# Graph layer 2: the per-step copies of edge columns and source indices, moved from VectorE to ScalarE

### What does this kernel compute?

```python
h = maximum(layernorm(x), 0)
xs = s @ W_up0 / 32**0.5;  xv = einsum('nmc,mk->nkc', v, W_up1) / 32**0.5   # s, v: columns of h
w  = (silu(silu(emb(weight) @ w0 + b0) @ w1 + b1) @ w2 + b2).reshape(-1, 4, 32)
ss, vv = xs[senders], xv[senders]                       # the gather of each edge's source row
Y1 = 3**0.5 * edge_vec / norm(edge_vec)
m0 = w[:, 0] * ss
m1 = w[:, 1][:, :, None] * ss[:, :, None] * Y1[:, None, :]
m2 = w[:, 2][:, :, None] * vv
m3 = w[:, 3] * einsum('emc,ec->em', vv, Y1) / 3**0.5
x  = x + (segment_sum(concat(m0, m3, m1, m2), receivers) @ W_out) / 16
```

### Which lines change?

Both copies of a step are issued by ScalarE, behind a wait on the messages of four steps before; the first four steps' copies wait for `windows_ok` and `unit_ok`. `C` is ScalarE's copy. The other branch, for inputs that do not fit the windows, stays as it was.

```diff
@@ ScalarE
             with act.If(flag == 0):
                 F = K["f1"]
+
+                def stage(j, s):
+
+                    hold(act)
+                    act.wait_ge(F["mids_ok"], steps(j, s - GSLOT))
+                    q = s % RING
+                    tiles = bass.DynSlice(j * RING + s, TPS, step=STEPS)
+                    C(st_edge[:, q, :, :], edge[:, tiles, :])
+                    C(gidx[:, q, :], edge[:, tiles, 0]).then_inc(F["staged"], 1)
+                act.wait_ge(windows_ok, 1)
+                act.wait_ge(unit_ok, PASSES + LEAD)
+                for s in range(GSLOT):
+                    stage(0, s)
                 mlp(F, 0, 1)
                 mlp(F, 0, 2)
                 act.wait_ge(added["f1"][0], 16 * ADD_LEAD)
...
                     for q in range(RING):
                         if q == 4:
                             radial(j + 1)
+                        stage(j, q + GSLOT)
                         mlp(F, j, q + 3)
@@ VectorE
-                for s in range(GSLOT):
-                    stage1("f1", 0, s)
                 near_rows1(0, 0)
...
                         dve.wait_ge(F["summed"], steps(j, q - 1))
                         dve.wait_ge(F["mids_ok"], steps(j, q))
-                        stage1("f1", j, q + GSLOT)
                         if q % 4 == 0:
```

### What does the profiler show before the change?

How to read it: one execution, slowest core, us unless ns; L and a number is a source line. 1 busy time by engine, 2 the same in 40 slices (tenths; PEclk the granted TensorE clock), 3 DMA queues, 4 the chain that set the end, 5 groups by cost and what they waited for, 6 DMA issues and landing times.

```text
span 4578.8 us, 84331 instructions
## 1 busy us (share of the span) xinstructions
PE 3279.3 (72%) x19280; PEld 2202.3 (48%) x19408; DVE 3016.8 (66%) x10939; ACT 1670.1 (36%) x3745; POOL 3123.9 (68%) x3172
## 2 busy tenths in 40 slices
PE   6965566666666666666687778777777777777777
PEld 5923334555555555555575434433433434344445
DVE  8946676767777777777775666666556666666663
ACT  1331114555555555555523222222222222222222
POOL 3017777777777777777723777777777777777773
PEclk7576657888888887877898999999999999999999
DMA  8344446666666655555566312121112121211123
GB/s 284 116 160 160 150 147 216 216 231 211 222 226 214 209 188 183 190 178 195 186 222 147 79 56 58 56 58 56 57 56 57 56 57 57 57 56 57 56 57 109
DMA packets 329784, 612.06 MB, mean 134 GB/s; under 512 B 78098, under 2 KB 185922, under 8 KB 329730
## 3 DMA queue, kind: packets, MB, share of 16 engines
q1 hardware_dynamic: 229010, 399.20, 26.5%
q0 software_dynamic: 100720, 212.29, 14.7%
HBM read 393.11 MB, written 218.09 MB: 133 GB/s over the span
## 4 chain that ended last, share of the span: by engine, by line
POOL 29%; issue 23%; PE 16%; DMA 15%; DVE 10%; ACT 3%; SPq 2%; DVEq 1%; POOLq 0%; ACTq 0%
POOL gmem L605 23%; DMA slots<-msg,sidx 11%; PE bank L1673 6%; POOL slots L690 6%; PE bank L1683 3%; PE bank L1559 3%; DMA gmem<-xtab,gidx 2%; SPq L455 2%; ACT gmem L860 1%; PE bank L1592 1%; DVE same L1259 1%; DVE same L1254 1%; ACT msg L875 1%; DVE rk L1265 1%; DMA arena<-slots 1%
## 5 line engine op out<-in xcount | busy, mean ns | idle before, releaser
L605 POOL DMA_INDIRECT gmem<-xtab,gidx x1568 | 1557.6, 993 | 631.3 <-issue 612.3
L690 POOL DMA_INDIRECT slots<-msg,sidx x1564 | 1522.7, 974 | 642.4 <-issue 435.5
L1220 DVE TENSOR_TENSOR coef_mem<-gmem,st_edge 128x384 f32<-128x384 f32 x392 | 228.5, 583 | 780.5 <-DMA gmem<-xtab,gidx 780.5
L1673 PE MATMUL bank<-arena,gmem 128*128 128x128 f32 x4000 | 636.8, 319 | 29.7 <-DVE gmem L1379 22.9
L1673 PEld LDWEIGHTS bank<-arena,gmem 128*128 128x128 f32 x4000 | 571.8, 225 | 42.4 <-issue 15.5
L1683 PE MATMUL bank<-coef_mem 128*128 128x128 f32 x3136 | 541.2, 328 | 70.3 <-DMA coef_mem<-ytab 59.3
L860 ACT ACTIVATE gmem<-iota,arena 128x128 f32<-128x128 f32 x1560 | 485.4, 391 | 276.8 <-DMA arena<-slots 276.8
L1305 DVE TENSOR_REDUCE dupd<-rk 128x4 f32<-128x200 f32 x393 | 201.0, 511 | 535.0 <-DMA slots<-msg,sidx 521.5
L1683 PEld LDWEIGHTS bank<-coef_mem 128*128 128x128 f32 x3136 | 492.4, 239 | 78.6 <-issue 72.3
L1789 PE MATMUL bank<-coef_mem 128*32 128x256 f32 x3136 | 514.4, 408 | 0.0
L875 ACT COPY msg<-bank 128x512 f32<-128x512 f32 x392 | 227.6, 581 | 783.6 <-PE bank L1683 495.8
(11 more groups left out here) (208 smaller groups left out, 5225.2 us busy)
## 6 DMA issues: line engine op xcount, KB each, us to landing
arena<-slots SPq DMA_DIRECT2D x250, 544.0 KB
arena<-tyb SPq DMA_DIRECT2D x99, 512.0 KB
arena<-dlb SPq DMA_DIRECT2D x99, 512.0 KB
slots<-zero SPq DMA_DIRECT2D x30, 1360.0 KB
coef_mem<-ytab SPq DMA_DIRECT2D x392, 64.0 KB
gmem<-xtab,gidx POOLq DMA_INDIRECT x1568
slots<-msg,sidx POOLq DMA_INDIRECT x1564
slots<-zero SPq DMA_DIRECT2D x1, 13328.0 KB, 38.4
```

The source lines that it names most:

```text
L605: pool.indirect_dma_start(gat[:, s % slots, i, :], None, tab, IX(ap=gidx[:, s % RING, i:i + 1], axis=0)).then_inc(got[k][s % slots], 16)
L690: pool.indirect_dma_start(slots, IX(ap=sidx[:, q % TPS, i:i + 1], axis=0), msg_out[:, q % TPS, i, :], None).then_inc(sent[q % TPS], 16)
L1220: V.tensor_tensor(vdot[:, :, :, :], gv, unit, ALU.mult).then_inc(own, 1)
L1673: last = T.matmul(bank[4 + k % 2][:, k // 2 * P:(k // 2 + 1) * P], node_hot[:, g % 4, i, :], mbuf[:, k, j, 0:P], start=(j == 0), stop=(j = ...
```

### How fast was the old version?

| | before |
|---|---|
| median of 3 runs (lowest to highest) | 4572.26 us (4571.88 to 4575.0) |
| the profiled execution: its time / its span | 4580.6 us / 4578.8 us |
| PE, DVE, ACT, POOL busy, share of the span | 72%, 66%, 36%, 68% |
| 3000 to 3400 us: PE, DVE, ACT, POOL busy, of 400 us | 306.01, 240.09, 112.59, 306.42 |
| share of the chain that ended last: POOL, issue, PE, DMA, DVE | 29%, 23%, 16%, 15%, 10% |

### What did the forecast say?

The prediction took the second layer to be bound by GpSimd's back-to-back gathers. It summed about 4572 - 12 + 2 = 4562 us, took 4566 because nearly nothing gained was likelier, and gave 4538 to 4592.

### Did it help?

New time over old: 0.9948, so faster.

| | before | after |
|---|---|---|
| median time | 4573.2 us (4571.88 to 4575.0, 5 runs) | 4549.05 us (4542.34 to 4558.42, 5 runs) |
| ratio, 95% interval | | 0.9948 (0.9934 to 0.9963) |
| profiled execution: time / span | 4580.6 / 4578.8 us | 4558.42 / 4556.6 us |

The account below looks back on a forecast made before the run.

Parts of the forecast that it names:

- The layer is bound by GpSimd: Second layer: GpSimd issues gathers back to back, 1072.2 us busy and 328.5 us of gaps in 1400 us.
- VectorE's copies lie in its slack: Second layer: two copies taken from VectorE, about 0.3 us a step, some 130 us over 392 steps, bring nothing directly.
- ScalarE has room, and no gather waits for its copies: Second layer: ScalarE, busy 112.59 of 400 us, would make the copies some 15 us ahead of their gather.
- Copies that run inside a gather may be what makes it take 1.04 us: Steady stretch: if copies lengthen 32 of 192 gathers by about 0.09 us, 24 us would go over 2,020 us.
- half of 24 us as the gain: Second layer's gathers: 12 us gained, half of 24, because line 1465, which stays, was held as likely a cause.
- The other suspect named there: Line 1465, which stays: gathers of 1.04 us begin just after it; held as likely a cause as the copies.
- The gathers of 1.3 us under the first product as the way to slower: Gathers shift against line 1220, twice as many take 1.3 us: adds 48 us, 4620 us; slower by over 0.2% 0.20.
- The layer starts 2 us later: Start of the second layer: costs some 2 us, since ScalarE copies only after its own node work.
- 4566 us: Whole kernel: the predicted time, between 4538 and 4592 us; faster by over 0.2% was given 0.42.
- the 12 us of the wrong term: Second layer's gathers: the gain entered in the sum, half of the 24 us if copies make gathers take 1.04 us.

### Why was the prediction right, and where it was not?

The main cause: the second layer is bound by GpSimd's gathers, and removing the copies let the compiler put the wait for gathered rows on an instruction of its own ahead of VectorE's first product, so that in six steps of eight the product, and all that follows it in the step, starts 0.09 us later against the gathers. A gather that begins 0.06 us or more after the first product has begun, or 0.02 us or more after the instruction of the destination matrix, is held up by it, by about 0.35 and 0.1 us; a gather that begins first is not. The shift moved many pairs to the harmless side: gathers of 1.15 us or more fell from 132 to 58 of some 1540, the mean gather from 993 to 974 ns, and 1568 gathers at 19 ns less are 30 us, of which the later start of the layer and its first hundred gathers took some 7 back; the kernel became faster by 24 us. It is shown by the old kernel with nothing changed but three fulfilled waits repeated ahead of the product, which took 4524.01 us where the kernel before took 4545.08 (ratio 0.9953), beside 0.9958 of the changed kernel in the same set of runs; and by the changed kernel with a one-column memset there, which had 1.0006 to the kernel before in its own set.

- *The layer is bound by GpSimd, and VectorE's copies lie in its slack.* Right. The idle time of VectorE before the first product grew from 541.6 to 603.1 us in 1400 us, and with the copies left on VectorE but issued ahead of the waits the ratio was 0.9951, so taking their 0.3 us of work a step away is not what brings the gain. With the copies on ScalarE and a memset that put the old wait back, it was 1.0006 (0.9996 to 1.0015): with some 2 us for the later start, that leaves the work itself a worth of 4 us at most (an estimate from this interval).
- *ScalarE has room, and no gather waits for its copies.* Right, but for the first gathers of the layer: from 3000 to 4400 us all of GpSimd's idle time is issue. Its two copies take 201 and 195 ns and are done some 13 us ahead of their gather (15 forecast).
- *Copies that run inside a gather may be what makes it take 1.04 us; half of 24 us as the gain.* This term of the sum was wrong. The other suspect named there, the destination matrix, was the one: 232 of 240 such gathers in the kernel before began just after it, their cost stayed at 22.8 and 22.7 us in the measured pair, and with the copies in their old place and only the waits repeated, 295 became 135.
- *The gathers of 1.3 us under the first product as the way to slower, by a shift of gathers against it.* The mechanism was the right one and its sign was not. The forecast had the gather beginning just after the product (as at 3828.37 us, where a gather of 1.30 us begins 0.08 us after it; the forecast's own rows show such a gather without the product) and gave no reason for a shift either way; the edit set it. The waits that stand ahead of the product in the built kernel would have pointed to it: the wait for rows alone before, all four after.
- *The layer starts 2 us later.* Right: the first gather came 3.9 us later, 2 of them behind ScalarE's activations, the rest from before the layer.
- *4566 us.* 17 us more than measured, and faster as forecast, but by luck: the 12 us of the wrong term stood in for 27 us that the long gathers gave back, less what the start and the first hundred gathers took.

What stays open: why the landing of rows is 0.05 us later against the gathers in the later sets of runs, where the kernel before took 28 us less; 2 us of the first pair, in gathers under 1 us; and why the row-picking instruction holds no gather though it reads SBUF twice.

### What carries over to other kernels?

Where an engine issues DMAs back to back and is the bottleneck, look at the lengths of single issues, not at their mean: two or three distinct lengths can mean that something holds some of them, and the instruction of another engine that began just ahead of them is the first suspect. A change that takes an instruction away from between two waits can also change which instruction carries the waits, and that can move all that follows by a tenth of a microsecond; before putting a gain down to the work saved, keep the work and move only the waits. A gain of this kind depends on a phase of 0.05 us, and should be measured again in another set of runs.

### What did the runs show of the hardware that I had not expected?

- A gather's length depends on which of two engines starts first, with an edge between 0.03 and 0.06 us under the first product (0 of 195 long on one side, 98 of 98 on the other, in the trace of the kernel before) and at 0.01 us under the matrix of destinations.
- A held gather ends as if it waited for the end of VectorE's instruction. It takes 0.945 us plus the time from its start to that end, less 0.124 us, with a scatter of 0.003 us for both instructions in all eight traces. Under a product of 0.56 us a gather that begins 0.05 us behind it takes 1.3 us, and one that begins 0.4 us behind it is not held.
- The one that comes second pays, and the gather pays more: with product and gather starting within some 0.01 us the product took 0.60 us in place of 0.56, and the gather its 0.95; the product pays most, 0.63 us, when the gather begins 0.04 us behind it, just short of the edge. Beyond it the gather takes 1.3 us and the product 0.56.
- A wait that sits on an instruction of its own delayed the next one by 0.09 us: 2.54 to 2.63 us from gather to product in the kernels built so, and 0.02 to 0.12 us from the landing of the rows.
- Fp32 copies of 24 and 4 columns from SBUF to SBUF on VectorE cost a gather beside them about 1 ns in the mean. Of 195 gathers that began while one of these copies ran, in the traces with the copies on VectorE, none took 1 us (0.947 us in the mean). No run tried longer copies.
